# The attention stage's difference and decay tiles, moved from SBUF to PSUM

**Trace summary.** How to read it: one execution, slowest core, us unless ns; L and a number is a source line. 1 busy time by engine, 2 the same in 40 slices (tenths; PEclk the granted TensorE clock), 3 DMA queues, 4 the chain that set the end, 5 groups by cost and what they waited for, 6 DMA issues and landing times.

```text
span 2324.3 us, 34016 instructions
## 1 busy us (share of the span) xinstructions
PE 1677.2 (72%) x7745; PEld 1064.2 (46%) x7745; DVE 1479.5 (64%) x2831; ACT 732.5 (32%) x1841; POOL 1249.9 (54%) x1207
## 2 busy tenths in 40 slices
PE   1877787677778846878877888788676676576564
PEld 0255554444555534555555555556443333333332
DVE  2687878667787835666666666667564566556464
ACT  1452322222232321122122222222453444444343
POOL 4015666555666563544544544552245767767575
PEclk9989999988999968898999989999797888979798
DMA  9923443333344333555555555654222322222220
GB/s 129 142 38 76 89 86 85 71 77 75 81 88 86 82 94 105 163 152 163 166 147 165 167 147 164 174 167 142 55 69 51 64 56 62 64 54 65 52 64 20
DMA packets 408085, 232.10 MB, mean 100 GB/s; under 512 B 305989, under 2 KB 381958, under 8 KB 408046
## 3 DMA queue, kind: packets, MB, share of 16 engines
q1 hardware_dynamic: 312158, 152.47, 24.3%
q0 software_dynamic: 44864, 65.52, 13.2%
q10 hardware_dynamic: 51024, 13.68, 5.4%
HBM read 141.71 MB, written 92.64 MB: 101 GB/s over the span
## 4 chain that ended last, share of the span: by engine, by line
PE 23%; another core or an unknown queue 15%; issue 12%; DVE 8%; ACT 5%; DMA 1%; DVEq 1%; POOL 0%; ACTq 0%; SPq 0%; POOLq 0%
PE bank L975 8%; PE bank L1096 3%; PE bank L1017 2%; PE bank L1115 2%; DVE arena L1335 1%; PE bank L1089 1%; PE bank L968 1%; PE bank L935 1%; ACT arena L880 1%; ACT arena L892 1%; PE bank L1110 1%; PE bank L1043 1%; DMA arena<-T 1%; ACT lnq L887 1%
## 5 line engine op out<-in xcount | busy, mean ns | idle before, releaser
L975 PE MATMUL bank<-Wk,arena 128*128 128x320 f32 (+1 forms) x2352 | 717.4, 499 | 109.7 <-issue 63.4
L587 POOL DMA_INDIRECT gath<-T,gidx x392 | 386.2, 985 | 376.0 <-ACT gidx L681 265.9
L975 PEld LDWEIGHTS bank<-Wk,arena 128*128 128x128 f32 (+1 forms) x2352 | 354.1, 204 | 387.8 <-issue 292.4
L587 POOL DMA_INDIRECT gath<-M,gidx x196 | 215.2, 1098 | 219.8 <-ACT gidx L831 108.5
L594 POOL DMA_INDIRECT T<-srow,sidx x196 | 212.7, 1085 | 204.0 <-ACT srow L770 156.5
L587 POOL DMA_INDIRECT gath<-in_x_dram,gidx x196 | 205.3, 1048 | 194.3 <-ACT gidx L676 135.8
L1343 DVE TENSOR_TENSOR arena<-bank,A 128x320 f32<-128x320 f32 x392 | 191.0, 487 | 170.4 <-PE bank L975 87.4
L594 POOL DMA_INDIRECT out_dram<-srow,sidx x196 | 214.8, 1096 | 69.9 <-issue 64.4
L758 ACT ACTIVATE arena<-bank 128x256 f32<-128x256 f32 (+1 forms) x392 | 165.2, 433 | 243.7 <-PE bank L968 126.5
L968 PE MATMUL bank<-ident,arena 128*128 128x128 f32 x980 | 177.0, 281 | 69.3 <-DVE arena L1323 53.8
L1017 PE MATMUL bank<-rootpair,nhT 128*128 128x128 f32 x784 | 119.8, 301 | 98.4 <-ACT nhT L798 41.5
(11 more groups left out here) (185 smaller groups left out, 2864.6 us busy)
## 6 DMA issues: line engine op xcount, KB each, us to landing
arena<-T SPq DMA_DIRECT2D x48, 816.0 KB
T<-arena SPq DMA_DIRECT2D x96, 272.0 KB
T<-zero ACTq DMA_DIRECT2D x1, 13281.2 KB, 117.3
B<-arena SPq DMA_DIRECT2D x49, 256.0 KB
arena<-B SPq DMA_DIRECT2D x49, 256.0 KB
arena<-in_x_dram SPq DMA_DIRECT2D x48, 256.0 KB
out_dram<-arena SPq DMA_DIRECT2D x48, 256.0 KB
begins_cut<-begins_d SPq DMA_DIRECT2D x49, 128.5 KB
```

Of the source, the lines that this page charges most:

```text
L587: pool.indirect_dma_start(out=gath[slot][:, j, k, 0:width], out_offset=None, in_=table, in_offset=bass.IndirectOffsetOnAxis(gidx[slot][:, ...
L975: return pe.matmul(bank[2 + r][:, 0:KO], ZT[q][rows, chunk, :], Wk[n - 1][rows, weights].rearrange("p k o -> p (k o)"), start=start, stop= ...
```

**Timings so far.**

- median of three runs: 2373.45 us (2333.59 to 2376.21)
- the profiled execution: 2326.09 us, its span 2324.3 us
- mean granted TensorE clock in it: 0.896
- busy, whole span: TensorE / VectorE / ScalarE / GpSimd: 72% / 64% / 32% / 54%
- the attention's sum scans, first to last start: 1701.5 to 2309.2 us, 49 of them

**Computes.**

```python
logits = w1[target] - w2[source] + d
seg_max = segment_max(logits, target)
e = exp(logits - seg_max[target])
denom = segment_sum(e, target)
out = segment_sum((e / denom[target]) * (w3[source] + d), target)
```

**Change tried.** The difference (`rise`) is written over the scores in their PSUM bank. ScalarE reads it there and makes the decay (`gain`, `d0`) there too, and the sum scan reads the decay from PSUM. Two SBUF tiles go. The bank may be filled again for the group after next only when the sum scan is done, no longer after the subtraction; one wait of VectorE goes.

```diff
-        pp, d0, rise = (att_mem.take([P, EG]) for _ in range(3))
+        pp = att_mem.take([P, EG])
...
                 if g.within(G):
+                    rise = decay = bank[2 + g.parity]
                     wait(act, at["s1"], g, "rise")
                     wait(act, at["s2"], g - 1, "scan")
                     act.activation(pp[:, :], rise[:, :], ACT.Relu, scale=-1.0).then_inc(at["exp"].sem, 1)
                     wait(act, at["exp"], g, "fall")
                     act.activation(pp[:, :], pp[:, :], ACT.Exp, scale=-1.0).then_inc(at["exp"].sem, 1)
-                    act.activation(d0[:, :], rise[:, :], ACT.Relu).then_inc(at["exp"].sem, 1)
+                    act.activation(decay[:, :], rise[:, :], ACT.Relu).then_inc(at["exp"].sem, 1)
                     wait(act, at["exp"], g, "gain")
-                    act.activation(d0[:, :], d0[:, :], ACT.Exp, scale=-1.0).then_inc(at["exp"].sem, 1)
+                    act.activation(decay[:, :], decay[:, :], ACT.Exp, scale=-1.0).then_inc(at["exp"].sem, 1)
...
-                    offsets(e, 2, "s1", "rise")
+                    offsets(e, 2, "s2", "scan")
...
                 wait(dve, s1, g, "max")
-                wait(dve, at["exp"], g - 1, "gain")
-                V_.tensor_tensor(rise[:, :], bank[2 + g.parity][:, :], held[g.parity][:, 0:EG], ALU.subtract)\
+                V_.tensor_tensor(bank[2 + g.parity][:, :], bank[2 + g.parity][:, :], held[g.parity][:, 0:EG], ALU.subtract)\
                     .then_inc(s1.sem, 1)
...
-                V_.tensor_tensor_scan(sums[g.parity][:, :], d0[:, :], pp[:, :], sums[1 - g.parity][:, EG - 1:EG],
+                V_.tensor_tensor_scan(sums[g.parity][:, :], bank[2 + g.parity][:, :], pp[:, :], sums[1 - g.parity][:, EG - 1:EG],
                                       ALU.mult, ALU.add).then_inc(s2.sem, 1)
```

**Forecast.** It took no engine as full and a ring of waits through ScalarE as the attention's bound. 2373.45 - 4.4 gave 2369 us, put at 2366 us for unevenly lying runs, range 2324 to 2388 us.

**After the run.** New time over old: 1.0204, so slower.

The changed kernel takes 2419.81 us (median of ten runs, 2383.37 to 2456.74) against 2366.64 us for the kernel before (ten runs, 2333.49 to 2405.3). The ratio is 1.0204, with a 95% interval of 1.0117 to 1.0291: slower by some 50 us, and the interval lies on both sides of 2%. The ratio compares the faster executions of each kernel alone, and so differs a little from the quotient of the medians, 1.022.

A forecast was written before the change was run, and what follows sets the result against it.

The forecast's parts named there:

- The path: Attention, start of L877 to start of L887: these 2.37 us of each group were taken to set the pace.
- ScalarE's four functions: Attention: four ScalarE functions in a row after the subtraction, three of them now reading PSUM.
- ring of waits: Attention, each group: maximum scan, subtraction, four ScalarE functions, then the next group's square, variance and factor in ScalarE's queue.
- three PSUM reads: Three ScalarE functions reading PSUM: 0.03 us saved on each, 0.09 us a group, 4.4 us over 49.
- The sum scan itself: VectorE's sum scan in the attention: off the path, and not shortened from 1.28 us by reading PSUM.
- The subtraction's write to PSUM: VectorE's subtraction in the attention: already reads PSUM, and its write there was let cost nothing.
- The bank's later release: Scores' PSUM bank: should not be waited for, since the next filling comes a whole group after the sum scan.
- up to 30 us of its time: GpSimd under the sum scan: ending the SBUF contention frees up to 0.6 us x 49 of its time.
- off the path: GpSimd in the attention: its freed time counts nothing, as it idles 108.5 us awaiting ScalarE's index copy.
- the 4.4 us that the sum counted: The forecast's only counted gain: 0.09 us a group from ScalarE reading PSUM, x 49, taken off 2373.45 us.
- The way to the other side: ScalarE and VectorE writes to PSUM cost 0.2 us more on three ring instructions: 29 us, about 2400 us; no separate chance.

**Why the prediction was wrong.**

The prediction was 2366 us, in a range of 2324 to 2388 us and within 2%; measured were 2419.81 us, outside the range, and a ratio of 1.0204, whose interval lies on both sides of 2%.

The main cause: the change took away a delay that VectorE's sum scan gave GpSimd, and the denser stream of indirect DMAs brought more stretches of 2 to 7 us in which ScalarE stands idle though its inputs are made. In the profiled executions ScalarE's idle time of this kind grew from 147.6 to 208.9 us and the attention from 607.7 to 659.2 us. With the decay alone back in SBUF the kernel took 0.986 of the time before (1.003 by the medians of all executions); with the decay alone moved to PSUM, 1.012 (1.017). With all of the change and a pause of 0.54 us on GpSimd for each group, the attention took 609.4 us and the kernel's median was 0.994 of the one before. With three of a group's four scatters left out, of both kernels, the change made the attention 20 us shorter instead of 51.5 us longer.

Point by point:

- The path. The prediction said that ScalarE's four functions lie on a ring of waits, 2.37 us from the first to the next group's square, and that three PSUM reads make it 0.09 us shorter. That held: the median over the 48 groups fell from 2.38 to 2.27 us, and the first function from 626 to 593 ns. As a gain of the attention it was sized too small: with three scatters left out of both kernels, where nothing hides it, the groups became 0.42 us shorter, not 0.09. Part of that are six groups of 11.4 to 11.7 us that the changed kernel no longer has; the cause of these was not looked for.
- The sum scan itself. It was to stay at 1.28 us, and did (1283 ns). The subtraction's write to PSUM was to cost nothing: it went from 692 to 700 ns, 0.4 us in all.
- The bank's later release was not to be waited for, and wasn't: TensorE's idle time ahead of the next filling is 0.0 us. The wait that VectorE lost was not counted; in the groups looked at the subtraction now starts 0.04 us after the maximum scan's end instead of 0.12 us.
- GpSimd. The prediction saw that the two SBUF operands of the scan hold GpSimd up, and sized it well: up to 30 us of its time, and its busy time fell by 33.7 us, from 412.7 to 379.0 us. The Trainium skill says the same ("SBUF — State Buffer", Who interferes with whom: a VectorE instruction with two SBUF inputs contends with a GpSimd instruction that reads SBUF). The trace agrees: an indirect DMA instruction took 1.71 us under the old scan and 0.97 us under the new one.
- The step that failed is the next, which put the effect of a faster GpSimd at nothing: GpSimd stood idle for 108.5 us before the gathers, waiting for ScalarE's index copy, "so I count it as off the path". Idle time shows that GpSimd has slack on average. It doesn't show that its pace is without effect on others. In the same trace stood 147.6 us of idle time of ScalarE that nothing explained, and groups of 15 to 24 us among groups of 9.8 us; the prediction neither asked what these were nor what they cost. With three of a group's four scatters left out they vanish, and the kernel before takes 483.9 us for the attention instead of 607.7. Of these 124 us the long groups make up an estimated 100: 12 groups of 18.7 us in the mean, against 10.1 us a group without them. That is far more than the 4.4 us that the sum counted.
- The way to the other side that it named was a cost of 0.2 us for each write to PSUM, and gave 2400 us. No row showed such a cost, and the runs don't either: ScalarE's two writes to PSUM take 579 and 582 ns, against 613 and 629 ns in SBUF before, and VectorE's 700 ns against 692. That 2400 us lies nearer to the measured time is luck.

How GpSimd's stream keeps ScalarE idle stays open. The traces narrow it. Of these unexplained waits of ScalarE 36 are longer than 1.9 us in the kernel before and 41 in the kernel after, and all of them stand before instructions that wait for a signal of TensorE (the copy of the transposes, the square, the logarithms). In each the trace records the signal, a semaphore's update, at most 0.11 us before ScalarE starts, though the product that gives it had ended (by its modelled end) at least 1.5 us earlier. In one such case after the change ScalarE's square started at 2016.14 us, the update stands at 2016.12, and the product had ended at 2007.86. In the kernel before, VectorE's maximum scan, whose product began at 2034.49, and ScalarE's logarithm, whose transposes began at 2030.46, start within 0.04 us of each other:

```profile
2030.46 1.12 PE L1130 MATMUL bank<-ident,arena 128*128 128x128 f32 x4
...
2034.49 2.07 PE L1096 MATMUL bank<-arena,Wqk 128*128 128x512 f32 x2 [2.91 <-DVE arena L1553]
...
2040.84 1.28 DVE L1565 TENSOR_TENSOR_SCAN arena<-bank,arena,begins_cut 128x512 f32<-128x512 f32 x1 [5.23 <-remote]
2040.88 0.39 ACT L863 ACTIVATE arena<-bank 128x256 f32<-128x256 f32 x1 [7.17 <-remote]
```

So TensorE's signals arrive late, and here two arrive together. SyncE, which issues DMAs, is slow in the same groups. In the kernel after, 95 of its 686 instructions in the attention take 0.6 to 0.8 us, and 84 of these lie in the 16 groups of 15 us or more; with only one scatter of four kept, 13 are so long in the kernel before and 2 in the changed one. One pair of its DMA issues stands 0.87 us apart in an undisturbed group and 5.04 us in the disturbed one after it. This points to something that several engines share:

```profile
1998.44 0.52 SPq L539 DMA_DIRECT2D arena<-MT  x1
1999.31 0.34 SPq L542 DMA_DIRECT2D begins_cut<-begins_d  x1
...
2009.65 0.02 SPq L539 DMA_DIRECT2D arena<-MT  x1
2014.69 0.70 SPq L542 DMA_DIRECT2D begins_cut<-begins_d  x1
```

The number of bytes moved is hardly the reason: over 17 us of a disturbed group after the change the DMA engines are 16% busy. None of this was tried by itself.

**What to carry to other kernels.**

An engine with idle time can still set the pace of others: before a change that makes GpSimd's DMA stream denser, look for idle time of the critical engines that nothing in the profile explains, and price the change by the groups that it disturbs, not only by the undisturbed one. Freeing a shared resource can have an effect even if its user has slack. Where GpSimd issues indirect DMAs back to back, fewer of them, or a short pause between them, may be worth far more than nanoseconds off the ring of waits: here leaving out three of a group's eight DMAs shortened the attention by 124 us, and a pause of 0.54 us a group took back the loss of the change. A pause in the kernel before was not tried.

**What the runs showed of the hardware.**

- A GpSimd indirect DMA instruction that starts under a VectorE scan with two SBUF operands is held up: of 36 in the kernel before that began with over 0.3 us of the sum scan left, 34 took over 1.5 us and at most 1.91, with a median of 1.83 us. VectorE's own time doesn't change (1284 ns). With one operand in PSUM it isn't held up: 28 such took 0.94 to 0.99 us.
- ScalarE reads and writes PSUM a little faster than SBUF: 593 ns from PSUM to SBUF and 582 ns within PSUM, against 626 and 629 ns within SBUF, for 128x512.
- With eight indirect DMAs per group, some 1.3 us apart, ScalarE stood idle for 2 to 7 us at a time until a signal of TensorE was recorded, at least 1.5 us after the product that gives it had ended, and 12 (before) and 16 (after) of 48 groups took 15 us or more; with five per group there was no such stretch.
- A stretch of idleness costs beyond itself: TensorE stood idle for 8.26 us, its granted clock was 0.52 over 17 us that began within that stretch, and the next two products took 2.05 us together instead of 1.10 us in the group before.
